# Scores signalled per key block, and a plan with other durations, in a fused attention and channel-mix layer

## What was changed

The semaphore of the scores counts once per key block, and the exponential of a block waits for that block alone. In the plan, durations, latencies and transfer times get other values, a switch of TensorE between kinds of matmul has a cost of its own, and attention steps and key or value tiles are not taken by TensorE before what frees their destination has been placed.

```diff
+LATENCY = {"exp": 0.14, "ev": 0.16, "u": 0.15, "eps": 0.15}
+SWITCH = {("W", "S"): 0.15, ("D", "S"): 0.108, ("S", "W"): 0.10, ("S", "D"): 0.096, ("D", "W"): 0.106, ("W", "D"): 0.15}
...
-                op[7] = max([0.0] + [self.done[a] for a in op[3]])
+                op[7] = max([0.0] + [self.done[a] for a in op[3]]) + (0.35 if op[2][0] == "w" else 0.0)
...
-            self.dma_free = max(self.dma_free, end) + mb / 0.33
-            self.done[key] = self.dma_free + 1.8
+            self.dma_free = max(self.dma_free, end) + mb
+            self.done[key] = max(self.dma_free, end + (0.8 if key[0] == "spread" else 0.2)) + 2.1
         else:
-            self.done[key] = end + 0.1
+            self.done[key] = end + LATENCY.get(key[0], 0.11)
...
-            add(("w", n), {"POOL": 0.6}, after + [("scr",) + w], prio=1, mb=1.0)
+            add(("w", n), {"POOL": 0.6}, after + [("scr",) + w], prio=1, mb=3.4)
...
-            add(("diff",) + item[1:], {"POOL": (0.9 if g < LAST else 0.2) + n / 512}, ...
+            add(("diff",) + item[1:], {"POOL": (1.05 if g < LAST else 0.25) + n / 500}, ...
...
-            add(("exp", k), {"ACT": 0.06 + 2 * n / 1150},
-                [("scores", i)] + ...
+            add(("exp", k), {"ACT": 0.175 + 2 * n / 1200},
+                [("scores", k)] + ...
...
-        add(("spread", g, t), {"SP": 0.6 * 8}, [("recip", g, t), before(NB, "scale")], mb=0.3)
+        add(("spread", g, t), {"SP": 5.7}, [("recip", g, t), before(NB, "scale")], mb=1.4)
...
-                keys = [bank_reader[b] for b in range(ND, ND + 4) if bank_reader[b]] + [("ev", ("Q", g, t))]
+                keys = [bank_reader[b] for b in (ND, ND + 1) if bank_reader[b]] + [("ev", ("Q", g, t))]
+                late = bank_reader[ND + 2]
+                if late and late not in done:
+                    return None
...
-                us = sum(n / 2400 for *_, n in blocks(i)) + 0.15
+                us = SWITCH.get((last, "S"), 0.0)
...
+            if what == "S":
+                first, second = [n / 2400 for *_, n in blocks(i)]
+                mid = now + first
+                wait += max(0.0, (done[late] if late else 0.0) - mid)
+                now = max(mid, done[late] if late else 0.0) + second
+                ends.append((mid + 0.33, now + 0.33))
...
+    def outlet(item):
+        what, g = item[:2]
+        if g and g % NSP == 0 and what in "KV":
+            return ("scores", 2 * LASTUNIT[g - 1, item[2]] + 1) if what == "K" else ("attended", LASTUNIT[g - 1, NPAIR - 1])
+        return None
+
     def dense_cost():
         item = den[at["d"]][1]
+        if outlet(item) and outlet(item) not in done:
+            return None
...
-        us = HALF * n / SPW if item[0] != "T" else 0.11 * n / 128 + 0.2
+        us = HALF * n / SPW if item[0] != "T" else 0.108 * n / 128
...
-        done["mm", item] = end + 0.15
+        done["mm", item] = end + 0.28
...
-                mi.then_inc(sem["scores"], 1)
+                    mi.then_inc(sem["scores"], 1)
...
-                se.wait_ge(*at["scores", i])
+                se.wait_ge(*at["scores", k])
```

More of the change, by code:

```diff
@@ L274, in plan, with switch @@
     s = Schedule()
+    s.free["POOL"], s.free["SP"] = 1.6, 1.1
     done, add = s.done, s.add
     HALF = 0.863
-    copy = {"DVE": 0.70, "ACT": 0.60}
+    copy = {"DVE": 0.70, "ACT": 0.61}
+    mode = ["W"]
+    def switch(to):
+        return SWITCH.get((mode[0], to), 0.0)
     lasts = {"T": [], "R": [], "F": []}
@@ L292, in weight @@
         if USES.index(w) == n:
-            add(("w", n), {"POOL": 0.6}, after, prio=1, mb=2.0,
-                then=lambda: add(("scr",) + w, {"SP": 0.6}, [("w", n)], mb=1.0))
+            add(("w", n), {"POOL": 0.6}, after, prio=1, mb=7.6,
+                then=lambda: add(("scr",) + w, {"SP": 0.55}, [("w", n)], mb=3.3))
         else:
-            add(("w", n), {"POOL": 0.6}, after + [("scr",) + w], prio=1, mb=1.0)
+            add(("w", n), {"POOL": 0.6}, after + [("scr",) + w], prio=1, mb=3.4)
     def after_weight(item):
@@ L304, in xt @@
         if g < G:
-            add(("xt", g), {"POOL": 0.6}, [("mm", XMM[g - 1])] if g > 2 else [("mm", XMM[0])], prio=1, mb=2.0)
+            add(("xt", g), {"POOL": 0.6}, [("mm", XMM[g - 1])] if g > 2 else [("mm", XMM[0])], prio=1, mb=7.6)
     for i in range(4):
@@ L313, in plan @@
                 for qq in range(4):
-                    add(("xtq", qq), {"POOL": 0.55}, [], mb=0.5)
+                    add(("xtq", qq), {"POOL": 0.55}, [], mb=1.9)
             if (n, q) == (2, 0):
-                add(("xt", 1), {"POOL": 0.55}, [], mb=2.0)
-            add(("wq", n, q), {"POOL": 0.55}, [], mb=0.5)
+                add(("xt", 1), {"POOL": 0.55}, [], mb=7.6)
+            add(("wq", n, q), {"POOL": 0.55}, [], mb=1.75)
     every = [("wq", n, q) for n in range(len(START)) for q in range(4)]
     for n in range(len(START)):
-        add(("scr",) + USES[n], {"SP": 0.6}, every, mb=1.0)
+        add(("scr",) + USES[n], {"SP": 0.55}, every, mb=3.6)
     def load_x(g, u):
@@ L324, in load_x @@
                  else ("mm", XMM[g]) if u < 2 else ("mm", OMM[g - 1]))
-        add(("x", g, u), {"SP": 0.6}, [after], mb=0.5)
+        add(("x", g, u), {"SP": 0.4}, [after], mb=2.0)
     def inputs(item, half):
@@ L367, in dense_finished @@
             elif what == "K":
-                old = ("scores", LASTUNIT[g - 1, item[2]]) if c == 0 and g else None
+                old = ("scores", 2 * LASTUNIT[g - 1, item[2]] + 1) if c == 0 and g else None
             else:
@@ L405, in dense_finished @@
             add(ev, {"DVE": 0.2 + n / 1000, "ACT": 0.18 + n / 1200}, [mm] + old, prio=2 - late)
-            add(("diff",) + item[1:], {"POOL": (0.9 if g < LAST else 0.2) + n / 512}, [ev] + sq + first, prio=4 - 2 * late,
+            add(("diff",) + item[1:], {"POOL": (1.05 if g < LAST else 0.25) + n / 500}, [ev] + sq + first, prio=4 - 2 * late,
                 then=lambda: mixes(g, us, ch))
@@ L459, in store @@
     def store(g, u):
-        add(("y", g, u), {"SP": 0.6}, [("apply", "b", g, u)], mb=0.5,
+        add(("y", g, u), {"SP": 0.4}, [("apply", "b", g, u)], mb=1.6,
             then=(lambda: load_x(g + 1, u)) if g + 1 < LAST else None)
@@ L466, in scores_finished @@
         for k, j, d, q0, n in blocks(i):
-            add(("exp", k), {"ACT": 0.06 + 2 * n / 1150},
-                [("scores", i)] + ([("attended", (k - NP) // 2)] if k >= NP else [])
+            add(("exp", k), {"ACT": 0.175 + 2 * n / 1200},
+                [("scores", k)] + ([("attended", (k - NP) // 2)] if k >= NP else [])
                 + ([("sum", (k - NP) // 2)] if k >= NP and not on_diagonal((k - NP) // 2) else []), prio=1)
         if on_diagonal(i):
-            add(("mask", i), {"DVE": 0.52}, [("exp", 2 * i), ("exp", 2 * i + 1)], prio=0)
+            add(("mask", i), {"DVE": 0.47}, [("exp", 2 * i), ("exp", 2 * i + 1)], prio=0)
         else:
@@ L475, in scores_finished @@
             before = [("sum", i - 1)] if j else [("attended", FIRSTDIAG[divmod(n - 1, NPAIR)])] if n else []
-            add(("sum", i), {"DVE": 1.5 if j else 0.75}, [("exp", 2 * i), ("exp", 2 * i + 1)] + before, prio=2.5)
+            add(("sum", i), {"DVE": 1.6 if j else 0.74}, [("exp", 2 * i), ("exp", 2 * i + 1)] + before, prio=2.5)
         if i == LASTUNIT[LAST, 3]:
             for n in (NW - 2, NW - 1):
-                add(("w", n), {"POOL": 0.6}, [("scores", i), ("scr",) + USES[n]], mb=1.0)
+                add(("w", n), {"POOL": 0.6}, [("scores", 2 * i + 1), ("scr",) + USES[n]], mb=3.4)
     def attended_finished(i):
@@ L517, in att_cost @@
     def att_cost(step):
-        now, wait = s.free["PE"], 0.0
+        now, wait, last, ends = s.free["PE"], 0.0, mode[0], []
         for what, i in step:
@@ L521, in att_cost @@
             if what == "S":
-                keys = [bank_reader[b] for b in range(ND, ND + 4) if bank_reader[b]] + [("ev", ("Q", g, t))]
+                keys = [bank_reader[b] for b in (ND, ND + 1) if bank_reader[b]] + [("ev", ("Q", g, t))]
+                late = bank_reader[ND + 2]
+                if late and late not in done:
+                    return None
                 if j >= 4 * (g % NSP):
                     keys.append(("ev", ("K", g, t)))
-                us = sum(n / 2400 for *_, n in blocks(i)) + 0.15
+                us = SWITCH.get((last, "S"), 0.0)
+                last = "S"
             else:
@@ L533, in att_cost @@
                     keys.append(("u",) + p)
-                us = sum(n for *_, n in blocks(i)) / 2400 + 0.11
+                us = sum(n for *_, n in blocks(i)) / 2400 + SWITCH.get((last, "D"), 0.0)
+                last = "D"
                 if diag:
@@ L547, in att_cost @@
             now = max(now, r) + us
-        return wait, now
+            if what == "S":
[4 more added lines that the diff above has]
+                ends.append((mid + 0.33, now + 0.33))
+            else:
+                ends.append((now + 0.33,))
+        return wait, now, last, ends
```

(31 more changed lines are left out.)

## The program it belongs to

```python
q, k, v = x @ Wq.T, x @ Wk.T, x @ Wv.T            # by heads
attn = softmax(q @ k.T / sqrt(64) + causal_mask)
x = layernorm(x + (attn @ v) @ Wo.T)
x_prev = shift_by_one_token(x)
xr = mu_r * x + (1 - mu_r) * x_prev
xk = mu_k * x + (1 - mu_k) * x_prev
out = sigmoid(xr @ W_r.T) * (square(relu(xk @ W_k.T)) @ W_v.T)
y = layernorm(x + out)
```

## Where the time went without the edit

| | |
|---|---|
| device time, three executions | 1303.82, 1306.78, 1307.06 us (median 1306.78) |
| span of the profiled execution, slowest core | 1305.2 us (all cores 1298.2 to 1305.2) |
| TensorE matmul busy | 1202.2 us (92%) |
| VectorE / ScalarE / GpSimd busy | 847.7 / 743.9 / 375.0 us |
| mean granted TensorE clock, cores | 0.961 to 0.971 of full speed |
| chain that ended last | TensorE 67%, DMA 9%, ScalarE 5%, issue 5% |
| weights per load from the scratch copy, issue to landing | 6.3 us |

### Its profile

One profiled execution on the slowest core, in us unless ns is written; L12 is line 12 of the kernel. 1 busy time (PEld: TensorE's weight loads), 2 busy tenths in 40 slices (PEclk: granted clock), 3 DMA queues, 4 the chain that ended last, 5 costly groups with the idle time before them and its releaser, 6 DMA issues.

```text
span 1305.2 us, 44125 instructions; the slowest of 8 cores (1298.2 to 1305.2 us)
## 1 busy us (share of the span) xinstructions
PE 1202.2 (92%) x17636; PEld 575.2 (44%) x17636; DVE 847.7 (65%) x1232; ACT 743.9 (57%) x1019; POOL 375.0 (29%) x477
## 2 busy tenths in 40 slices
PE   5999998889979999999998999799998899879996
PEld 1445443334433444445664455344443344334453
DVE  0015477868766777862656476457877687678896
ACT  1246666667666776764334554567766677467231
POOL 4001215321153011551216311432113502143152
PEclk9999998899988999999999999899998899889998
DMA  9985854753622337235673447252371234642203
GB/s 141 191 253 137 202 112 133 167 178 101 224 76 75 115 120 236 71 107 163 202 233 123 143 157 237 72 168 77 131 222 52 91 113 147 203 162 79 109 26 130
DMA packets 55352, 185.17 MB, mean 142 GB/s; under 512 B 11888, under 2 KB 28144, under 8 KB 39920
## 3 DMA queue, kind: packets, MB, share of 16 engines
q0 software_dynamic: 19152, 117.45, 31.4%
q1 hardware_dynamic: 36000, 64.89, 15.6%
HBM read 157.39 MB, written 31.46 MB: 145 GB/s over the span
## 4 chain that ended last, share of the span: by engine, by line
PE 67%; DMA 9%; ACT 5%; issue 5%; SPq 5%; DVE 4%; POOL 3%; ACTq 0%; DVEq 0%; POOLq 0%
PE DB L842 45%; PE S L917 8%; PE PVb L967 8%; SPq L1355 5%; DMA rb<-rec 5%; ACT P L1047 5%; PE S L842 3%; DMA kact<-xt 2%; DMA x<-x 1%; DMA y<-x 1%; PE DB L951 1%; DVE rec L1109 1%; PE DB L901 1%; DVE x L1171 1%; POOL QO L1303 1%
## 5 line engine op out<-in xcount | busy, mean ns | idle before, releaser
L1047 ACT ACTIVATE P<-S 128x1024 bf16<-128x1024 f32 (+3 forms) x640 | 538.5, 894 | 178.3 <-PE S L917 175.7
L842 PE MATMUL DB<-xT,ring 128*32 128x512 bf16 (+1 forms) x3200 | 216.4, 382 | 14.3 <-DMA xT<-xt 11.3
L917 PE MATMUL S<-QO,Kt 64*128 64x512 bf16 (+3 forms) x1280 | 187.5, 360 | 39.0 <-ACT P L1047 37.8
L967 PE MATMUL PVb<-P,Vt 128*32 128x512 bf16 (+3 forms) x2560 | 184.8, 366 | 11.4 <-DVE u_s L1215 9.4
L1303 POOL TENSOR_TENSOR QO<-u_s,rb 128x512 bf16<-128x512 f32 x63 | 84.0, 1333 | 376.1 <-DMA rb<-rec 344.2
L842 PEld LDWEIGHTS DB<-xT,ring 128*32 128x32 bf16 (+1 forms) x3200 | 109.8, 97 | 96.1 <-issue 24.5
L1239 POOL DMA_DIRECT2D ring<-wscr x88 | 51.4, 584 | 319.5 <-PE DB L842 233.6
L917 PEld LDWEIGHTS S<-QO,Kt 64*128 64x128 bf16 x1280 | 49.3, 94 | 187.9 <-issue 186.9
L1128 DVE TENSOR_TENSOR psum<-psum,P 128x1024 bf16<-128x1024 bf16 x144 | 117.7, 818 | 15.0
L1126 DVE TENSOR_TENSOR psum<-psum,P 128x1024 bf16<-128x1024 bf16 x144 | 105.0, 729 | 32.7 <-ACT P L1047 32.1
L842 PE MATMUL DB<-ring,QO 128*32 128x512 bf16 (+1 forms) x1808 | 112.7, 384 | 7.5 <-DVE x L1147 5.3
(11 more groups left out here) (133 smaller groups left out, 1347.0 us busy)
## 6 DMA issues: line engine op xcount, KB each, us to landing
ring<-wscr POOLq DMA_DIRECT2D x88, 1024.0 KB, 6.3
rb<-rec SPq DMA_DIRECT2D x504, 32.0 KB, 3.1
x<-x SPq DMA_DIRECT2D x28, 512.0 KB, 9.4
y<-x SPq DMA_DIRECT2D x28, 512.0 KB, 6.8
wscr<-ring SPq DMA_DIRECT2D x12, 1024.0 KB, 6.1
xT<-xt POOLq DMA_DIRECT2D x6, 1024.0 KB, 12.3
ring<-wq POOLq DMA_DIRECT2D x8, 256.0 KB, 22.0
ring<-wk POOLq DMA_DIRECT2D x8, 256.0 KB, 22.6
```

Of the source, the lines that this page charges most:

```text
L842: mi = nc.tensor.matmul(out=out[r:r + w], lhsT=lhs[:, r:r + w], rhs=rhs, start=(cch == 0), stop=(cch == NCH - 1))
L917: mi = nc.tensor.matmul(out=S[k % 2][:, 512 * hh:512 * hh + n], lhsT=Kt[r, T * t + 128 * j:T * t + 128 * j + 128], rhs=QO[g % 2][r, SPW * ...
L967: mi = nc.tensor.matmul(out=PVb[r:r + 32, q0:SPW], lhsT=Vt[:, D * j + 128 * t + r:D * j + 128 * t + r + 32], rhs=P[:, o:o + n], start=j == ...
L1047: nc.scalar.activation(out=P[:, p0:p0 + 1024].rearrange("p (h w) -> p h w", w=512)[:, :, 0:n], in_=S[k % 2][:].rearrange("p (h w) -> p h w ...
```

## Timing with the edit

The edit saved 1.2% of the run time.

The changed kernel took 1289.97 us, the median of four executions (1289.44 to 1292.57), against 1306.67 us, the median of four of the kernel before (1303.82 to 1307.06): a ratio of 0.9879, 95% interval 0.9864 to 0.9895. At 1306.67 us that ratio is 15.8 us less; the two medians differ by 16.7. Medians and ratios from here on are of executions in which no die as a whole ran at a lower clock, and a ratio comes with its measurement and need not be the quotient of two medians.

A forecast was written before the change was run, and what follows sets the result against it. TensorE was taken to bound the kernel, busy 1202 of 1305 us. Gains of 12 us from the signal and 3 us from the plan gave 1306.8 - 15 = 1292 us, range 1270 to 1309.

The forecast's parts named there:

- The loop that the forecast was built on: Attention without dense products beside it: ScalarE idles 0.69 us per unit; a signal per block cuts a unit from 2.63 to 1.94 us.
- a ceiling of 23 us: Score matmuls waiting for exponentials: 67 waits, about 34 units, times 0.69 us, the most the signal could gain.
- the plan's 3 us: Plan's durations, transfers and latencies nearer the trace: 3 us gained off the other waits and the slow clock.
- the 12 us of the forecast: Half the ceiling at the score matmuls' waits, kept because part returns at later waits and units among dense products gain nothing.
- The slow side: In-order engines wait behind badly timed work; normalization and PV-copy waits double: plus 20 us less 10, 1317 us; chance slower 0.17.

## Review

### Why the prediction was right

The kernel went from 1306.7 to 1290.0 us. The main cause is the score semaphore that counts per key block: with it alone, in the unchanged orders, the kernel took 1295.8 us against 1305.7 (ratio 0.9916), and without it the new plan gained nothing that can be measured (0.9983, interval 0.9962 to 1.0004). Between the changed kernel and the same durations without the signal, with the plan told, lie 13.6 us.

**The loop that the forecast was built on.** I read from the trace that ScalarE stops 0.69 us between units where no dense product is beside them, because the next exponential waits for both blocks' scores, and that a unit would go from 2.63 to 1.94 us. It did: with the signal alone six exponentials ran without a gap in 5.60 us, 1.87 us for a unit, and the score matmuls of a unit returned after 1.83 us.

**The size, and where it was booked.** I took 34 units x 0.69 us as a ceiling of 23 us and kept half, 12 us, as waiting that TensorE would lose after what the waits behind it give back. The half was a guess. The signal alone gave 0.0084 x 1306.7 = 11.0 us (9.9 by the two medians), so the sum came out; the way to it did not. On the slowest cores the wait of the scores for the exponentials fell by 12.5 us (37.8 to 25.3), yet TensorE's idle time stayed as it was (103.0 to 102.9 us; mean over the cores 100.4 to 97.0). Matmul by matmul, on the four cores that can be compared so, 12.2 us were gained at that wait and 8.2 lost at other waits, 3.1 of them at the PV copy, so that 4 us of waiting are left; 6.0 us (1.3 to 8.5 by core) were gained where matmuls follow each other without a wait, by the higher clock. I had put the clock only among the plan's 3 us, as a side effect. That a net waiting of 4 us and a clock of 6 us add up to nearly the 12 us of the forecast is in part luck.

TensorE's busy time shows the clock's part: it fell by 9.1 us (1200.4 to 1191.3, mean over the cores) for the same matmuls in the same order, with the mean granted clock up from 0.965 to 0.974, so a core spent about 67 us at the lower level instead of 91. Not all of the 9.1 us is time won, for some of those matmuls lie in stretches that ScalarE paces. A place where it was won is the dense product behind the stretch at 390 us: its 96 matmuls took 6.42 us before, partly at the lower clock, and 5.36 with the signal alone. No run changes the clock by itself, so the split between waiting and clock is an account read from the traces.

The Trainium skill, page "TensorE: Matmul & The Clock Gate", section "HAM oscillation — how this bites in real kernels", says that idle gaps between bursts of matmuls let the clock gate fall back to half, so that the next burst begins at half speed. The rows agree in the outcome: in the kernel before, score matmuls went from 0.39 to 0.61 us at 391 us, after a stretch in which idle times stood between them, and the dense product behind the stretch began at the lower clock. They do not show the one long wait of that section: no idle time in this stretch was longer than 0.98 us.

**The plan.** I allowed 3 us for the new durations, off the other waits and the slow clock. On top of the signal they brought 15.8 - 11.0 = 4.8 us, with intervals that overlap a little (0.9864 to 0.9895 against 0.9885 to 0.9946). They came from the other waits, as forecast: from the signal alone to the changed kernel the wait for the PV copy fell from 11.8 to 3.4 us, for the normalized x from 13.7 to 4.5. The new plan buys this by laying more attention into ScalarE-paced stretches: the scores wait 41.4 us for the exponentials where the signal alone left 25.3. Without the signal that is a bad bargain, 1323.4 us for the same orders, at a mean clock of 0.955 against 0.980 with it. The two parts therefore do not simply add.

**What the new durations are worth singly** stays open. With the transfer times alone put back, the changed kernel loses most of its gain (ratio 0.9969), and TensorE's idle time goes from 91.1 to 103.8 us. The new numbers are nearer the trace: for a weight tile on a free queue, from the start of the issuing instruction (0.6 us in both), the old plan reckoned 0.6 + 1.0 / 0.33 + 1.8 = 5.4 us, the new one 0.6 + 3.4 + 2.1 = 6.1, and the page shows 6.3. But orders alone move the time by as much as the plan's whole share on top of the signal: that kernel with the old transfer times is 0.9% slower than the changed one, and a reordering with the old durations and the signal gave 0.9957 where the same signal in the old order gave 0.9916 (intervals overlap). That the trace's durations are better because they are truer is argued, not shown.

**The slow side.** The risk I named, that the normalization and PV-copy waits double under the new order and the kernel ends at 1317 us, did not come: those waits fell. The new orders hold a loss of that size all the same, and it comes out when the signal is taken from them: 1323 us, through the scores' wait for the exponentials (61.8 us) and the clock (about 0.955), not through the waits I had named. The forecast had added the gains of the signal and the plan, 12 and 3 us, as if each stood by itself.

### What to carry to other kernels

Signal a finished piece as soon as its consumer can use it, above all where a short ring of buffers makes producer and consumer take turns: half a tile's delay is paid in every turn (here a unit went from 2.63 to 1.87 us). Expect part of a shortened wait to come back at the waits behind it (here 8.2 of 12.2 us). Price an idle gap of TensorE by what the clock does next as well as by its length: compare busy time for the same matmuls, since a gain can show there while the idle total stands still, and then find the dense work that really ran faster. And judge a static schedule together with the synchronization it assumes: one edit of a wait moved this one from 0.988 to 1.012 of the kernel before.

### What the runs showed of the hardware

I had not expected the granted clock to react so strongly to one short idle time per unit. In the unchanged order, closing a 0.69 us gap of ScalarE in each unit went with a mean clock over the eight cores of 0.91 instead of 0.66 from 360 to 370 us and of 0.93 instead of 0.69 from 390 to 400 us. In the kernel before, the clock of the slowest core fell near 390 us although no idle time of TensorE in the stretch was longer than 0.98 us. One core is a poor witness: in the same run and stretch the cores lay between 0.58 and 1.00, so a clock of a 10 us stretch should be read from all of them.

An exponential of 128 x 1024 took 1.02 to 1.03 us in the mean of its records in both kernels, but two in a row took 1.94 us and six in a row 5.60: each overlaps the next by about 0.1 us. So without gaps a unit came to 1.87 us, below the 1.94 of the forecast.
